# Graph layer with residual and layer norm: the first batch's two feature products taken in another order

**Profile.** One profiled execution on the slowest core, in us unless ns is written; L12 is line 12 of the kernel. 1 busy time (PEld: TensorE's weight loads), 2 busy tenths in 40 slices (PEclk: granted clock), 3 DMA queues, 4 the chain that ended last, 5 costly groups with the idle time before them and its releaser, 6 DMA issues.

```text
span 340.4 us, 6861 instructions
## 1 busy us (share of the span) xinstructions
PE 329.9 (97%) x2346; PEld 309.1 (91%) x2346; DVE 270.1 (79%) x688; ACT 256.5 (75%) x604; POOL 248.2 (73%) x282
## 2 busy tenths in 40 slices
PE   6999999999999999999999999999999999999992
PEld 4889998998989999898999989899998989999992
DVE  5698898797877879897987878788787968777675
ACT  3385948879696987969698796969879695979741
POOL 4336987979778795977779597787969774777822
PEclk9999999999999999999999999999999999999997
DMA  7997648537666473675647467564626453321204
GB/s 220 218 195 172 143 107 157 145 104 159 160 148 157 131 173 99 143 198 125 157 126 158 122 147 193 126 155 130 148 66 153 126 124 94 92 65 62 63 1 123
DMA packets 85050, 45.83 MB, mean 135 GB/s; under 512 B 33299, under 2 KB 83223, under 8 KB 85016
## 3 DMA queue, kind: packets, MB, share of 16 engines
q1 hardware_dynamic: 84340, 44.87, 55.3%
q10 hardware_dynamic: 612, 0.53, 0.5%
q0 software_dynamic: 64, 0.00, 0.0%
HBM read 36.97 MB, written 8.42 MB: 133 GB/s over the span
## 4 chain that ended last, share of the span: by engine, by line
PE 94%; DVE 3%; DMA 1%; issue 0%; ACTq 0%; POOLq 0%; DVEq 0%; POOL 0%
PE feat_ps L386 13%; PE feat_ps L388 13%; PE feat_ps L387 13%; PE hop_ps L440 9%; PE hop_ps L442 9%; PE hop_ps L441 9%; PE hop_ps L460 8%; PE hop_ps L457 8%; PE hop_ps L456 8%; DMA x_res<-in_x_dram 1%; PE hop_ps L415 1%; PE feat_ps L486 1%; DVE h L770 1%; DVE y L780 0%; PE si_ps L425 0%; DVE stats L787 0%
## 5 line engine op out<-in xcount | busy, mean ns | idle before, releaser
L944 POOL TENSOR_TENSOR alpha_low<-expo,alpha_high 128x512 fp32r<-128x512 f32 x64 | 85.6, 1358 | 9.6 <-DVE alpha_high L745 9.6
L386 PE MATMUL feat_ps<-w_high,xt_high 128*128 128x512 f32 (+1 forms) x256 | 87.3, 341 | 0.6 <-DVE xw L718 0.4
L387 PE MATMUL feat_ps<-w_low,xt_high 128*128 128x512 f32 (+1 forms) x256 | 86.9, 340 | 0.0
L388 PE MATMUL feat_ps<-w_high,xt_low 128*128 128x512 f32 (+1 forms) x256 | 86.7, 339 | 0.0
L931 POOL TENSOR_TENSOR g_low<-g,g_high 128x256 fp32r<-128x256 f32 x60 | 51.1, 852 | 30.1 <-ACT g_high L589 29.8
L440 PE MATMUL hop_ps<-g_high,alpha_high 128*128 128x258 f32 x256 | 72.8, 284 | 0.0
L442 PE MATMUL hop_ps<-g_high,alpha_low 128*128 128x258 f32 x256 | 72.3, 282 | 0.0
L441 PE MATMUL hop_ps<-g_low,alpha_high 128*128 128x256 f32 x256 | 71.8, 280 | 0.0
L460 PE MATMUL hop_ps<-g_low,alpha_high 128*128 128x256 f32 x240 | 67.1, 279 | 0.0
L457 PE MATMUL hop_ps<-g_high,alpha_low 128*128 128x256 f32 x240 | 67.1, 279 | 0.0
L456 PE MATMUL hop_ps<-g_high,alpha_high 128*128 128x256 f32 x240 | 67.0, 279 | 0.0
(11 more groups left out here) (93 smaller groups left out, 685.0 us busy)
## 6 DMA issues: line engine op xcount, KB each, us to landing
a_blk<-in_adj_dram SPq DMA_DIRECT2D x64, 256.0 KB, 4.5
x_res<-in_x_dram SPq DMA_DIRECT2D x62, 128.0 KB, 2.5
out_dram<-y SPq DMA_DIRECT2D x60, 128.0 KB, 2.5
x_blk<-in_x_dram SPq DMA_DIRECT2D x56, 128.0 KB, 3.6
si_row<-si_nodes SPq DMA_DIRECT2D x13, 256.0 KB, 3.5
w_raw<-in_L_gnn_Wk_dram SPq DMA_DIRECT2D x3, 256.0 KB, 4.5
x_res<-in_x_dram ACTq DMA_DIRECT2D x2, 128.0 KB, 3.8
wv_sb<-in_L_gnn_Wv_dram SPq DMA_DIRECT2D x1, 256.0 KB, 3.5
```

Of the source, the lines that this page charges most:

```text
L386: pe.matmul(ps, xh, w_high[:, dt, c0:c1], start=(dt == 0), stop=False)
L387: pe.matmul(ps, xh, w_low[:, dt, c0:c1], start=False, stop=False)
L388: mm = pe.matmul(ps, xl, w_high[:, dt, c0:c1], start=False, stop=(dt == DT - 1))
L944: pool.tensor_tensor(alpha_low[:, n.slot, j, :], expo[:, j, :], alpha_high[:, n.slot, j, :].bitcast(F32), ALU.subtract).then_inc(alpha_spl ...
```

**Timings so far.**

| | before |
|---|---|
| time, median of 3 runs (range) | 342.85 us (342.55 to 343.18) |
| the profiled execution: its time, its span | 342.19 us, 340.4 us |
| PE (matmul) busy | 329.9 us, 97% |
| DVE, ACT, POOL busy | 270.1, 256.5, 248.2 us |
| PE in the chain that ended last | 94% of the span |
| granted TensorE clock over the span | 0.995 |

**Task.**

```python
Xw = X @ Wv + bv
sj = Xw @ aw[:d, 0]
si = Xw @ aw[d:, 0]
e = leaky_relu(sj[:, None, :] + si[:, :, None] + ab[0], negative_slope=0.2)
alpha = A * exp(e)
transition = alpha / (sum(alpha, axis=-1, keepdims=True) + 1e-12)
H, Xk = 0, X
for k in range(3):
    H = H + Xk @ Wk[k] + bk[k]
    Xk = transition @ Xk                      # per batch
out = layernorm(x + relu(H))
```

**Patch.** For the first batch, TensorE first makes features_a of tiles 0 and 1, then features_b in the order 2, 3, 0, 1, then the spread of si, then features_a of tile 2, the second batch's transposes, and features_a of tile 3. W2 and W1 are loaded ahead of Wv and W0. Their low parts are made by VectorE, those of W0 by GpSimd; g2 of tiles 0 and 1 is taken out ahead of the leaky rectifier and the exponentials. The small load of aw goes to SP's queue, and bv's goes behind the loads of x on ScalarE's queue. The warm-up products of TensorE, 5 and 5 before, are 4, 2 and 1.

```diff
--- before.py
+++ after.py
@@ -12,7 +12,8 @@
 SLOPE = 0.2
 SUM_EPS = 1e-12
 VAR_EPS = 1e-5
-WARM_UPS = (5, 5)
+WARM_UPS = (4, 2, 1)
+FIRST_B = (2, 3, 0, 1)
 
 
 Batch = namedtuple("Batch", "at pair slot")
@@ -176,7 +177,7 @@
         w0_split = sem("w0_split")
         folded_high_made = sem("folded_high_made")
         folded_split = sem("folded_split")
-        wa_high_made = sem("wa_high_made")
+        wa_high_made = [sem(f"wa_high_made{dt}") for dt in range(DT)]
         wa_split = [sem(f"wa_split{dt}") for dt in range(DT)]
         natural_turned = sem("natural_turned")
         x_loaded = [sem(f"x_loaded{s}") for s in range(2)]
@@ -334,11 +335,12 @@
                     sp.dma_start(out_d[b.at, q], y[q * Q:(q + 1) * Q, b.slot]).then_inc(stored[b.slot], 16)
 
 
+            sp.dma_start(aw_sb[:, :, :], aw.rearrange("(h e) o -> o h e", h=2)).then_inc(aw_loaded, 16)
             load_res(FIRST, range(NQ // 2))
+            for c, k in enumerate((2, 1)):
+                sp.dma_start(w_raw[:, :, c * D:(c + 1) * D], wk_d[k]).then_inc(wa_loaded, 16)
             sp.dma_start(wv_sb[:, :, :], wv_d).then_inc(wv_loaded, 16)
             sp.dma_start(w_raw[:, :, WA:WA + D], wk_d[0]).then_inc(w0_loaded, 16)
-            for c, k in enumerate((2, 1)):
-                sp.dma_start(w_raw[:, :, c * D:(c + 1) * D], wk_d[k]).then_inc(wa_loaded, 16)
             load_a(FIRST)
             load_res(SECOND)
             load_x(THIRD)
@@ -377,8 +379,6 @@
                 for dt in range(DT):
                     if t == 0:
                         pe.wait_ge(xt_split, DT * n.at + dt + 1)
-                        if n == FIRST and c0 == WA:
-                            pe.wait_ge(w0_split, dt + 1)
                         if n == FIRST and c0 == 0:
                             pe.wait_ge(wa_split[dt], 1)
                     xh = xt_high[:, slot3(n), dt, t * P:(t + 1) * P]
@@ -389,6 +389,8 @@
                 return mm
 
             def features_b(n, t):
+                if n == FIRST and t < NT // 2:
+                    pe.wait_ge(g2_out, tile_of(FIRST, t))
                 if n == SECOND or n == THIRD:
                     pe.wait_ge(g2_out, tile_of(batch(n.at - 1), t))
                 if n == FOURTH:
@@ -398,7 +400,10 @@
                 split_product(feat_ps[:, t, 0:WB], WA, WA + WB, n, t).then_inc(featB_done, 1)
 
             def features_a(n, t):
-                if n.at < THIRD.at:
+                if n == FIRST:
+                    if t >= NT // 2:
+                        pe.wait_ge(xw0_kept, NT)
+                elif n == SECOND:
                     pe.wait_ge(xw0_kept, tile_of(n, t))
                 elif n != LAST:
                     pe.wait_ge(xw0_kept, tile_of(batch(n.at + 1), t))
@@ -520,18 +525,21 @@
 
             warm_up(WARM_UPS[0])
             spread_aw()
+            warm_up(WARM_UPS[1])
             pe.wait_ge(ident_made, 1)
             turn_natural(FIRST)
+            warm_up(WARM_UPS[2])
+            features_a(FIRST, 0)
+            features_a(FIRST, 1)
             sum_bias()
-            warm_up(WARM_UPS[1])
+            pe.wait_ge(w0_split, DT)
             pe.wait_ge(folded_split, 1)
-            for t in range(NT):
+            for t in FIRST_B:
                 features_b(FIRST, t)
             spread_si(FIRST)
-            for t in range(NT):
-                features_a(FIRST, t)
-                if t == 1:
-                    turn_natural(SECOND)
+            features_a(FIRST, 2)
+            turn_natural(SECOND)
+            features_a(FIRST, 3)
             pe.wait_ge(ones_made, 1)
             begin_hop1()
             for b in range(B):
@@ -640,36 +648,35 @@
                         deviate(b, t)
 
 
-            act.dma_start(aw_sb[:, :, :], aw.rearrange("(h e) o -> o h e", h=2)).then_inc(aw_loaded, 16)
-            act.dma_start(bv_sb[:, :, :], bv.rearrange("(o h e) -> o h e", o=1, h=1)).then_inc(bv_loaded, 16)
             for q in range(NQ // 2, NQ):
                 act.dma_start(x_res[q * Q:(q + 1) * Q, FIRST.slot], res_d[FIRST.at, q]).then_inc(res_loaded[FIRST.slot], 16)
+            act.dma_start(bv_sb[:, :, :], bv.rearrange("(o h e) -> o h e", o=1, h=1)).then_inc(bv_loaded, 16)
             act.preload_act_table(ACT.Exp)
             act.wait_ge(aw_spread, 1)
             act.copy(aw_row[:, :, :].rearrange("p m e -> p (m e)"), aw_ps).then_inc(aw_kept, 1)
+            high_x(FIRST, 0)
+            high_x(FIRST, 1)
+            act.wait_ge(wa_loaded, 2 * 16)
+            act.copy(w_high[:, 1, 0:WA], w_raw[:, 1, 0:WA]).then_inc(wa_high_made[1], 1)
+            act.wait_ge(w0_loaded, 16)
+            for dt in range(DT):
+                act.copy(w_high[:, dt, WA:WA + D], w_raw[:, dt, WA:WA + D]).then_inc(w0_high_made, 1)
             act.wait_ge(bk_loaded, 16)
             act.wait_ge(ab_loaded, 16)
             act.wait_ge(bias_dot_made, 1)
             act.copy(bias_high[:, :], bias_rows[:, :]).then_inc(bias_high_made, 1)
-            for dt in range(DT):
-                high_x(FIRST, dt)
-                act.wait_ge(w0_loaded, 16)
-                act.copy(w_high[:, dt, WA:WA + D], w_raw[:, dt, WA:WA + D]).then_inc(w0_high_made, 1)
             act.wait_ge(dots_made, 2 * DT)
             act.copy(w_high[:, :, WA + D:], w_raw[:, :, WA + D:]).then_inc(folded_high_made, 1)
+            high_g2(FIRST, 0)
             act.wait_ge(bias_summed, 1)
             act.copy(bias_row[:, :], bias_ps).then_inc(bias_sum_kept, 1)
-            act.wait_ge(wa_loaded, 2 * 16)
-            for dt in range(DT):
-                act.copy(w_high[:, dt, 0:WA], w_raw[:, dt, 0:WA]).then_inc(wa_high_made, 1)
+            high_g2(FIRST, 1)
             leaky(FIRST, 0)
             exponential(FIRST, 0)
             leaky(FIRST, 1)
             exponential(FIRST, 1)
-            high_g2(FIRST, 0)
             high_x(SECOND, 0)
             high_x(SECOND, 1)
-            high_g2(FIRST, 1)
             leaky(FIRST, 2)
             exponential(FIRST, 2)
             high_g2(FIRST, 2)
@@ -713,8 +720,8 @@
                 dve.tensor_tensor(xt_low[:, slot3(m), dt, :], natural_bank(dt), xt_high[:, slot3(m), dt, :].bitcast(F32),
                                   ALU.subtract).then_inc(xt_split, 1)
 
-            def keep_xw0(n, t):
-                dve.wait_ge(featB_done, NT * n.at + t + 1)
+            def keep_xw0(n, t, place=None):
+                dve.wait_ge(featB_done, tile_of(n, t if place is None else place))
                 dve.tensor_tensor(xw0[:, slot3(n), t, :], feat_ps[:, t, 0:WB], bias_row[:, :],
                                   ALU.add).then_inc(xw0_kept, 1)
 
@@ -873,6 +880,16 @@
                                      1.0, 0.0, ALU.mult, ALU.add,
                                      bias_rows[0:1, SJ:SJ + 1]).then_inc(bias_dot_made, 1)
 
+            dve.wait_ge(wa_loaded, 2 * 16)
+            dve.tensor_copy(w_high[:, 0, 0:WA], w_raw[:, 0, 0:WA]).then_inc(wa_high_made[0], 1)
+            dve.wait_ge(wa_high_made[0], 1)
+            dve.tensor_tensor(w_low[:, 0, 0:WA], w_raw[:, 0, 0:WA], w_high[:, 0, 0:WA].bitcast(F32),
+                              ALU.subtract).then_inc(wa_split[0], 1)
+            low_x(FIRST, 0)
+            dve.wait_ge(wa_high_made[1], 1)
+            dve.tensor_tensor(w_low[:, 1, 0:WA], w_raw[:, 1, 0:WA], w_high[:, 1, 0:WA].bitcast(F32),
+                              ALU.subtract).then_inc(wa_split[1], 1)
+            low_x(FIRST, 1)
             dve.wait_ge(wv_loaded, 16)
             dve.wait_ge(aw_kept, 1)
             for half, column in enumerate((WA + SJ, WA + SI)):
@@ -881,17 +898,14 @@
                                              1.0, 0.0, ALU.mult, ALU.add,
                                              w_raw[:, dt, column:column + 1]).then_inc(dots_made, 1)
                     dve.wait_ge(dots_made, half * DT + dt + 1)
-            low_x(FIRST, 0)
             dve.wait_ge(folded_high_made, 1)
             dve.tensor_tensor(w_low[:, :, WA + D:], w_raw[:, :, WA + D:], w_high[:, :, WA + D:].bitcast(F32),
                               ALU.subtract).then_inc(folded_split, 1)
-            low_x(FIRST, 1)
-            dve.wait_ge(wa_high_made, 1)
-            dve.tensor_tensor(w_low[:, 0, 0:WA], w_raw[:, 0, 0:WA], w_high[:, 0, 0:WA].bitcast(F32),
-                              ALU.subtract).then_inc(wa_split[0], 1)
+            low_g2(FIRST, 0)
+            low_g2(FIRST, 1)
             dve.wait_ge(bias_sum_kept, 1)
-            for t in range(NT):
-                keep_xw0(FIRST, t)
+            for place, t in enumerate(FIRST_B):
+                keep_xw0(FIRST, t, place)
             turn_adj(FIRST, 0)
             turn_adj(FIRST, 1)
             make_alpha(FIRST, 0)
@@ -901,8 +915,6 @@
             high_alpha(FIRST, 1)
             low_x(SECOND, 0)
             low_x(SECOND, 1)
-            low_g2(FIRST, 0)
-            low_g2(FIRST, 1)
             turn_adj(FIRST, 3)
             make_alpha(FIRST, 2)
             high_alpha(FIRST, 2)
@@ -1015,16 +1027,13 @@
```

(9 more changed lines are left out.)

**After the run.** Change in run time: +0.52%.

The changed kernel takes 344.38 us (median of 22 runs, 343.23 to 345.53) against 342.76 us of the kernel before in the same runs: ratio 1.0052, 95% interval 1.0041 to 1.0063. It is slower by 1.6 us in the medians, where 342.0 us had been forecast.

A forecast was written before the change was run, and what follows sets the result against it. TensorE, busy 97% of the span, was taken as the bound. The spread's end near 17.4 us plus about 4.5 us put begin_hop1 near 21.9 us, 0.9 us earlier, hence 342.0 us, range 341.1 to 343.1.

The forecast's parts named there:

- The change would be worth what it moves the start of hop 1: Whole kernel: the gain equals the move of begin_hop1, 22.79 us before, to near 21.9 us, 0.9 us earlier.
- Features_a would start near 9 us, in time that was warm-up: Kernel head: with W2 and W1 split first, features_a of tiles 0 and 1 starts about 9 us, while TensorE warms up.
- It would be done near 12.5 us: Kernel head: features_a of tiles 0 and 1 ends about 12.5 us, taking two of four tiles out before begin_hop1.
- The dots would end near 12.5 us and the spread near 17.4 us: Behind VectorE's splits: four dots, about 0.5 us each, end near 12.5 us; features_b starts near 13.2; spread ends near 17.4.
- From the spread, hop 1 would begin 4.5 us later, by ScalarE's chain and one subtraction: Spread to begin_hop1: rectifiers, exponentials, two casts and the last subtraction take about 4.5 us, against 6.65 us before.
- Alpha would come just in time, its last low part no later than 27.69 us: At hop 1: alpha's last low part ends no later than the 27.69 us of before, just in time.
- The other side was said to end at 343.6 us, by a late alpha holding hop 1: Half speed or late folded columns push the spread past 18.5 us; late alpha holds hop 1: 343.6 us; slower 0.14.

**Why the prediction was wrong.**

The forecast was a gain of about 0.9 us, and the change cost 1.6 us (344.38 against 342.76 us, ratio 1.0052, interval 1.0041 to 1.0063). The main cause: the spread of si, which starts the work on alpha, ends 2.34 us later (18.48 against 16.14 us), and the start of hop 1 follows it through ScalarE and VectorE. Even before the change that stretch was as much VectorE's as TensorE's: TensorE ran out of work at 22.67 us, and VectorE took out g2 of tile 0, for which the start of hop 1 also waits, until about 22.7. Having two of TensorE's tiles less in the stretch therefore saved nothing by itself, and the late spread delayed the chain on VectorE. With the spread put behind two tiles of features_a in the kernel before, and nothing else changed, hop 1 began 6.66 us after the spread's end, where it was 6.65 before, although TensorE had run out about 1 us earlier; the time was 345.50 us, ratio 1.0110. In the changed kernel the stretch is 5.77 us, 0.88 shorter: g2 of tiles 0 and 1 has been taken out by then, and hop 1 starts right behind the first of the second batch's subtractions, which ends about 5.6 us after the spread in all three kernels. 2.34 less 0.88 is the 1.46 us by which hop 1 begins later.

Step by step:

- **The change would be worth what it moves the start of hop 1.** Right in the main: hop 1 began 1.46 us later (24.25 against 22.79), and the span grew by 1.6 us.
- **Features_a would start near 9 us, in time that was warm-up.** Right: it started at 8.60 us.
- **It would be done near 12.5 us.** Wrong: it lasted to 13.8 us, since ten of the eleven steps between its twelve products of 512 columns took 0.42 us or more, at half of TensorE's speed. Work moved from a stretch at full speed (0.23 us apart) into one at half speed costs nearly double. With two more warm-up products ahead of it features_a ended at 12.5 us, but the time did not fall (344.63 us): the low part of the bias, which GpSimd now makes behind those of W0, held features_b to 13.79 us, and TensorE still idled 2.04 us for VectorE ahead of hop 1.
- **The dots would end near 12.5 us and the spread near 17.4 us.** The dots ended at 12.4 us, by luck: they began about 0.7 us earlier than the sum had it and took 2.6 us instead of 2, as two of the four took 0.83 us. The spread ended at 18.48 us, because features_b began at 14.18 instead of 13.2, behind the late features_a and the bias.
- **From the spread, hop 1 would begin 4.5 us later, by ScalarE's chain and one subtraction.** This is the step that failed most: it took 5.77 us. The sum left VectorE's own order out. The second batch's subtractions stand behind alpha 0, a transpose, and alpha 1, whose product takes 1.37 us beside GpSimd, in the kernel before too. The lines of before had shown it: the casts ended at 20.51 us, and the last subtraction began only at 21.68. With the two subtractions moved ahead of alpha 1, hop 1 began at 22.10 us and the kernel took 343.25 us.
- **Alpha would come just in time, its last low part no later than 27.69 us.** Wrong as a time, and without a price here: in the changed kernel it ended at 29.38 us, but hop 1 was late itself and did not wait for it. Once the subtractions came early, TensorE waited 0.60 us for VectorE to take out g2 later on, and the edit gave 0.9 us of span for a start 2.15 us earlier, 0.37 of it by a spread that was earlier in that execution. With the subtractions early and the longer warm-up together the kernel reached 342.80 us, ratio 1.0003: level, and no gain.
- **The other side was said to end at 343.6 us, by a late alpha holding hop 1.** The condition all but came true, with the spread's end at 18.48 us, near the 18.5 named; but the holder was the second batch's xt_low. A second term was missing: behind the 2.04 us of idle time TensorE's clock was lower in part of the executions. 10 of 22 show a mean granted clock of 0.990 or less, at a median of 344.98 us, the other 12 a median of 343.82.

How the 1.6 us are shared between hop 1's late start and the lower clock stays open. By the executions at the higher clock, hop 1's late start costs about 1.1 us (343.82 less 342.76), which leaves 0.5 for the clock. But with the idle time filled by seven products without use, the clock stayed at 0.994 or more in all five executions, and the kernel still took 343.98 us, 1.6 above the kernel before beside it (342.37). Open is also what the longer warm-up adds to the earlier subtractions: the timed medians differ by 0.45 us, the profiled spans by 0.1.

**What to carry to other kernels.**

Before moving work of the busiest engine ahead of a small hand-over, list what the hand-over starts on every other engine, in that engine's own order, and compare the end of each such chain with the end of the busiest engine's work: two chains that end within 0.1 us of each other, as here (22.67 and about 22.7 us), are both the limit, and taking work out of one of them gains nothing by itself. "TensorE is 97% busy" does not say that TensorE is the limit in a stretch of 6 us. And work moved into a warm-up stretch runs at the warm-up's speed, as features_a did here (0.43 us a product instead of 0.23).

**What the runs showed of the hardware.**

- Behind an idle time of about 2 us TensorE's clock was lower in some executions. Of the changed kernel and the one with two more warm-up products, whose profiles both have 2.04 us idle ahead of hop 1, 13 of 28 show a mean granted clock of 0.990 or less; of the one with the spread behind two tiles, whose profile has 2.91 us, five of six, and the sixth 0.992. Of the three kernels whose profiles have 0.24 to 0.41 us there it is one of 27, and 0.994 was the lowest of the kernel before. One profile shows where: with the longer warm-up and 2.04 us idle it has 0.53 and 0.50 from 24 to 27.5 us, which is the 1.2 GHz level.
- From 8.6 to 13.2 us the profile of the changed kernel shows a clock of 1.00, while the products of 512 columns start 0.43 us apart (1.2 GHz); later they start 0.23 us apart (2.4 GHz). Here, at the start of the execution, the spacing of equal products tells the speed, and the clock column does not.
- VectorE's instructions with two SBUF operands took longer beside a GpSimd subtraction. The product for alpha 1 took 1.37 us before and after the change, and 0.67 where GpSimd was done. Of the four folded dots two took 0.83 us instead of 0.43 while GpSimd split W0 (10.51 to 12.14 us); before the change, when GpSimd split W0 only behind the dots, one did, beside the low part of the bias.
